# Destinations of result rows on VectorE, and the last batch's row scatters in two groups of eight

### What is the reference?

```python
x = x + _L0_conv_ref(_ln_c(x), wq, wk, wv, mix, wo, bo)      # attention, per image
t = _to_tokens(x)                                             # 8192 tokens of 128
logits = xt @ Wr + br;  probs = softmax(logits)
top_p, top_idx = top_k(probs, 2);  weights = top_p / top_p.sum(-1)
h = gelu(einsum('end,edh->enh', xe, W1) + b1)                 # xe: normalised rows, HID = 512
y = einsum('enh,ehd->end', h, W2) + b2
out = (weights[:, :, None] * y[chosen experts]).sum(axis=1)
x = _from_tokens(t + out)
```

### What does the change do?

The destinations are calculated by VectorE, directly ahead of its multiplication by the weight, and GpSimd's calculation, which ran two tiles ahead of the sending, is gone. The 16 scatters of the last batch's rows, three behind each of tiles 8 to 12 and one behind tile 13, are now eight behind tile 8 and eight behind tile 9.

```diff
-SPREAD = [8, 8, 8, 9, 9, 9, 10, 10, 10, 11, 11, 11, 12, 12, 12, 13]
+SPREAD = [8, 8, 8, 8, 8, 8, 8, 8, 9, 9, 9, 9, 9, 9, 9, 9]
@@ GpSimd
-            def index(j):
-                wait(pool, t_x[j % XR], 16 * (j // XR + 1))
-                if j >= XR:
-                    wait(pool, t_sc[(j - XR) % YR], 64 * ((j - XR) // YR + 1))
-                nc.gpsimd.tensor_scalar(idx[j % XR][:, :], xrow[j % XR][:, :, C], -1.0, float(2 * NTOK),
-                                        ALU.mult, ALU.add).then_inc(t_ix, 1)
-
@@
-            index(0)
-            index(1)
             for j in range(NT):
-                if j + 2 < NT:
-                    index(j + 2)
                 if j == PAIRED:
                     paired(B - 1)
                     row_pair(B - 1)
@@ VectorE, weight_out(j)
                 wait(dve, t_yt, j + 1)
                 if j >= YR:
                     wait(dve, t_sc[j % YR], 64 * (j // YR))
+                ts(idx[j % XR][:, :], xrow[j % XR][:, :, C], -1.0, float(2 * NTOK), ALU.mult, ALU.add).then_inc(t_ix, 1)
                 w = xrow[j % XR][:, :, C + 1:C + 2].to_broadcast([P, 4, C])
                 tt(yrow[j % YR][:, :, :], YT.rearrange("p (i d) -> p i d", d=C), w, ALU.mult).then_inc(t_yw, 1)
```

### What did one profiled run look like?

One profiled execution on the slowest core, in us unless ns is written; L12 is line 12 of the kernel. 1 busy time (PEld: TensorE's weight loads), 2 busy tenths in 40 slices (PEclk: granted clock), 3 DMA queues, 4 the chain that ended last, 5 costly groups with the idle time before them and its releaser, 6 DMA issues.

```text
span 2830.6 us, 50941 instructions
## 1 busy us (share of the span) xinstructions
PE 2723.4 (96%) x19690; PEld 2553.9 (90%) x19690; DVE 2278.7 (81%) x3720; ACT 1634.9 (58%) x2650; POOL 1280.2 (45%) x985
## 2 busy tenths in 40 slices
PE   6999999999999999999999999999999999999995
PEld 5899989998999899998999899989999899988785
DVE  6788788878878888878888898888887888868563
ACT  3566546654666456654666366645666366667670
POOL 4144523544246514643355514651454325547883
PEclk9999999999999999999999999999999999999998
DMA  2645030102102021202111220202110201147785
GB/s 100 221 183 221 24 109 23 32 26 97 38 26 73 35 74 39 64 23 97 49 30 58 79 57 24 74 23 87 24 40 18 98 25 39 59 127 241 240 265 199
DMA packets 96342, 238.04 MB, mean 84 GB/s; under 512 B 19704, under 2 KB 24386, under 8 KB 96102
## 3 DMA queue, kind: packets, MB, share of 16 engines
q1 hardware_dynamic: 87014, 217.84, 23.4%
q0 software_dynamic: 9088, 16.94, 1.7%
HBM read 131.23 MB, written 105.30 MB: 84 GB/s over the span
## 4 chain that ended last, share of the span: by engine, by line
PE 72%; POOL 8%; DVE 8%; issue 6%; ACT 5%; DMA 1%; SPq 0%; POOLq 0%; DVEq 0%; ACTq 0%
PE PV L754 47%; PE ST L754 12%; PE MX L754 12%; POOL yrows L712 4%; POOL acc L640 1%; ACT qst L1211 1%; DVE E L1565 1%; ACT xr L1211 1%; ACT Eh L1211 1%; ACT E L1211 1%; DVE mcol L1600 1%; DVE E L1566 1%; DVE rt L1570 1%; POOL rows L665 1%; POOL rt L633 1%
## 5 line engine op out<-in xcount | busy, mean ns | idle before, releaser
L640 POOL TENSOR_TENSOR acc<-acc,tmp 128x256 f32<-128x256 f32 x448 | 706.3, 1577 | 1276.0 <-DVE tmp L1623 1274.0
L1211 ACT ACTIVATE Eh<-ST 128x1024 fp32r<-128x1024 f32 x512 | 525.3, 1026 | 673.4 <-PE ST L754 673.4
L754 PE MATMUL PV<-vh,Eh 128*128 128x258 f32 x4096 | 753.7, 286 | 0.0
L754 PE MATMUL PV<-vh,El 128*128 128x258 f32 x4096 | 745.7, 284 | 0.0
L754 PE MATMUL PV<-vl,Eh 128*128 128x256 f32 x4096 | 737.6, 281 | 4.4 <-DVE vl L1595 4.4
L1600 DVE TENSOR_REDUCE mcol<-MX 128x1 f32<-128x1024 f32 x512 | 624.8, 1220 | 122.7 <-PE MX L754 113.5
L754 PEld LDWEIGHTS PV<-vh,Eh 128*128 128x128 f32 x4096 | 615.9, 189 | 29.0 <-issue 6.7
L1609 DVE TENSOR_TENSOR El<-E,Eh 128x1024 fp32r<-128x1024 f32 x512 | 638.4, 1247 | 0.0
L754 PEld LDWEIGHTS PV<-vl,Eh 128*128 128x128 f32 x4096 | 600.2, 189 | 6.1 <-DVE vl L1595 6.1
L754 PEld LDWEIGHTS PV<-vh,El 128*128 128x128 f32 x4096 | 597.0, 189 | 0.2
L1211 ACT ACTIVATE E<-ST 128x1024 f32<-128x1024 f32 x512 | 522.0, 1020 | 0.0
(11 more groups left out here) (268 smaller groups left out, 3284.7 us busy)
## 6 DMA issues: line engine op xcount, KB each, us to landing
rows<-xr SPq DMA_DIRECT2D x68, 520.0 KB, 6.3
stk<-rt SPq DMA_DIRECT2D x64, 512.0 KB, 2.8
kst<-stk SPq DMA_DIRECT2D x192, 128.0 KB, 2.6
qst<-stk SPq DMA_DIRECT2D x192, 128.0 KB, 3.0
wt<-wall SPq DMA_DIRECT2D x39, 514.0 KB
wt<-wall SPq DMA_DIRECT2D x39, 512.5 KB, 4.9
xrow<-rows SPq DMA_DIRECT2D x39, 260.0 KB, 3.6
xr<-in_x_dram SPq DMA_DIRECT2D x8, 512.0 KB, 3.6
```

Source lines behind the costliest of these rows:

```text
L640: nc.gpsimd.tensor_tensor(acc[:, ic, :], acc[:, ic, :], tmp[:, p, :], ALU.add).then_inc(s_acc, 1)
L754: return nc.tensor.matmul(o, w, m, start=start, stop=stop)
L1211: return nc.scalar.activation(o, i, func, **kw)
```

### What were the times without the change?

| what | value |
|---|---|
| time, median of 3 runs | 2832.96 us (2831.38 to 2837.14) |
| profiled execution, its time | 2832.34 us, span 2830.6 us |
| TensorE, VectorE, ScalarE, GpSimd busy | 96%, 81%, 58%, 45% of the span |
| GpSimd's share of the chain that ended last, whole span | 8% |
| TensorE busy from 2720 to 2760 us | 40.00 of 40 us |
| GpSimd busy from 2720 to 2760 us | 33.40 of 40 us |
| TensorE's granted clock, 2640 to 2680 us | 0.92 of full speed |
| first scatter of results, last scatter of results | 2515.3 us, 2788.0 us |

### Did it help?

The kernel now needs 0.58% less time.

The changed kernel takes 2816.43 us (median; 2815.42 to 2818.19). The ratio to the kernel before is 0.9942, 95% interval 0.993 to 0.9954: 0.58% faster, some 16 us. The kernel before, run again beside it, took 2835.05 us (median of 4). Nearly all of the gain comes from the loop over the experts' tiles.

A forecast was written before the change was run, and what follows sets the result against it. GpSimd was taken to bound the tile loop, TensorE second. Its own saving of 10 us, smaller than the 17 us that VectorE's earlier last result allowed, was taken alone, with VectorE's new operation at nothing: 2823 us, range 2814 to 2832.

The forecast's parts named there:

- GpSimd sets the end of the loop over the tiles, TensorE is close behind: Loop over 39 expert tiles: from tile 8 GpSimd's queue never runs dry, 6.44 us per tile; TensorE is the second limit.
- Without the calculation a tile costs GpSimd 6.44 - 0.61 + 0.30 = 6.13 us, 9 to 10 us over 30 tiles: Behind tile 8: calculation (0.46 us) and wait behind it (0.15) go, the usual 0.30 us between scatters stays; saves 9 to 10 us.
- two bounds: End of the loop: GpSimd's own saving, 10 us, and at most 17 us from VectorE's earlier last result; the smaller was taken.
- VectorE's new operation costs nothing: Per tile: VectorE takes on a small operation but waits about 2 us for ScalarE, so it was counted as nothing.
- The early scatters close TensorE's wait of 6.03 us for tile 21: Last batch's scatters end near 2612 us, not 2637.87, so tile 21 loads earlier; TensorE's loss of 7 us in all goes.
- The last result comes near 2766 us, and the floor for the last scatter is 2771: Loop's end: VectorE's last result near 2766 instead of 2772.52, then four scatters of 1.28 us; gain at most 17 us.
- Strongest the other way: GpSimd falls into step with VectorE: Tile loop: waits like the 1.85 us scatter's grow to fill the saving, GpSimd stays at TensorE's pace; end about 2836 us.
- 2823 us, 2814 to 2832, faster with 0.72: Whole kernel: predicted time and range; chances faster 0.72, same 0.20, slower 0.08.

### Why was the forecast right in direction and too small?

The main cause: the calculation of the destinations on GpSimd kept its loop in step with VectorE at one tile of results per 6.44 us, TensorE's own pace, so that in the steady stretch GpSimd's backlog could not shrink. With the calculation gone, GpSimd sends a tile in 5.17 us, works off a lag of 21.9 us (tile 11) down to 1.5 us (tile 27), and the last scatter begins 15.95 us earlier. The lag runs from the start of VectorE's `yrow` operation to that of the tile's first scatter. The kernel went from 2835.05 to 2816.43 us, ratio 0.9942 (0.993 to 0.9954). With the move of the calculation alone the ratio was 0.9952 (0.9936 to 0.9969); with the early scatters alone 0.9992 (0.9982 to 1.0002); with both, and a useless operation of the same kind put back on GpSimd, 0.9995 (0.9985 to 1.0004). With the calculation done twice on GpSimd in the kernel before it was 1.0009 (0.9999 to 1.0018), and the steady tile stayed at 6.45 us.

- *GpSimd sets the end of the loop over the tiles, TensorE is close behind.* Right. With the useless operation put back, VectorE's last result came 5 us earlier than in the kernel before and the last scatter 3 us later: while GpSimd lags, an earlier result buys nothing.
- *Without the calculation a tile costs GpSimd 6.44 - 0.61 + 0.30 = 6.13 us, 9 to 10 us over 30 tiles.* This is the step that failed. It took the scatter of 1.85 us for a fixed cost. It was 0.97 us of work and 0.88 us of waiting for VectorE's subtraction (`hl`, 1.23 us, twice per tile), and that wait came from the phase that the calculation itself kept up. The term measured 6.44 - 5.17 = 1.27 us per tile, four times the 0.31 us that was forecast, for as long as there was a backlog. Little of it is the calculation's own work: in a stretch of the kernel before in which VectorE ran no subtraction, a tile cost GpSimd 5.26 us with its calculation, and four scatters alone cost 5.10. The forecast held this saving for the smaller of two bounds, 10 us against the 17 us that the last result allowed, and took the 10. GpSimd worked off its whole backlog, so the last result set the end, and the last scatter came 15.95 us earlier.
- *VectorE's new operation costs nothing.* Right: it takes 0.16 us, and VectorE's results still come 6.46 us apart.
- *The early scatters close TensorE's wait of 6.03 us for tile 21.* Right for the whole change, where two results 14.49 us apart came 6.46 us apart. It pays only together with the move, however: with the early scatters alone, the calculation stood behind the 16 scatters, held up SyncE's loads for 11.0 us at the longest, and TensorE waited 7.99 us for weights instead. With the move alone the wait was 2.28 us, since GpSimd was through with its scatters of rows at 2632.02 instead of 2637.87.
- *The last result comes near 2766 us, and the floor for the last scatter is 2771.* The last scatter came at 2772.06, but by two errors that cancel. The result came at 2762.29, as the two results on either side of the wait drew 8.03 us closer, a wait of 0.95 us for weights vanished too, and VectorE's results were 0.94 us ahead by tile 16 already, 0.62 of it from tile 0 on. Among the six kernels profiled, tile 0's result begins between 2513.20 and 2515.54 us, so that part is no gain of the change. The tail was 9.77 us instead of the 5.1 us for four scatters, because the last three results come only 2.63 and 4.15 us apart and GpSimd needs 5.1 us for each tile. That the two came together is luck.
- *Strongest the other way: GpSimd falls into step with VectorE, the held scatters fill what the calculation left, 2836 us.* The mechanism is real, but it described the kernel before. In the changed kernel it came back, with 2833.06 us, only when an operation was put back on GpSimd.
- *2823 us, 2814 to 2832, faster with 0.72.* Faster, inside the range; the gain was about 16 us where 10 were forecast.

What is not shown: why the step with five scatters holds itself. Scatters begin 1.275 us apart, one in five takes 1.05 us instead of 0.97, and 5 x 1.275 + 0.08 = 6.46 us is VectorE's cycle, which fits; no run changed that scatter. Nor did a run take the subtraction away, so that it holds the scatter rests on their timing. The 26 scatters before, and 14 of the 16 after, that began inside one ended within 0.06 us of the same distance behind its end, and in the stretch of 10.6 us before that has no subtraction none took more than 1.02 us.

### To carry to other kernels

Before an operation is priced at its own duration, look at its neighbours on the queue that are longer than their shortest: a scatter of 1.85 us beside others of 0.97 us is waiting, and what it waits for may go with the operation, or swallow what is saved. An engine that another holds up can fall into step with it, as GpSimd did here. Then a small operation costs either nothing (done twice, the calculation left the steady tile at 6.45 us) or much more than its length (the first one cost 1.27 us for 0.46 us), and the period in the timeline, not a sum of durations, tells which. A queue that lags behind its producer sets the end, and its lag at the last tile is read by setting each send beside the result that it sends.

### What did the runs show of the hardware?

An indirect DMA on GpSimd that began while VectorE ran a subtraction of two SBUF tensors (128 x 1024 elements, 1.23 us) ended 0.84 us behind the end of that subtraction, however early in it it had begun, from 0.05 us behind its start on (0.82 to 0.88 us before, 0.82 to 0.85 us after). In the stretch in which none was held it took 0.97 to 1.05 us. The other way round, a subtraction that began 0.10 or 0.25 us behind the start of a scatter took 1.23 us as ever. Where a scatter began 0.04 us behind the start of a subtraction, twice after, the scatter took 0.97 us and the subtraction 1.30.

With four scatters and one small operation per tile, GpSimd's lag settled, while it was in step, at distances of whole cycles: 9.4 us in the kernel before and with the early scatters alone, 22.2 us in the changed kernel with the useless operation added, 12.8 us or two cycles of 6.45 us more. With two small operations per tile it settled at 13.4 us, which is no whole cycle from either.
